# Layer 1's fast weights: 64 columns per head, exponentials with the maximum as bias, two head groups half a chunk apart

**Profile.** The page is one execution under the profiler, slowest core; times in us unless marked ns, Lnnn a source line. Parts: engine busy times, 40 slices in busy tenths (PEclk is TensorE's granted clock), DMA queues, the critical chain, the costliest instruction groups (busy, mean ns, idle before and its releaser), DMA issues. The chain is left out here.

```text
span 2641.9 us, 41249 instructions
## 1 busy us (share of the span) xinstructions
PE 2177.0 (82%) x15480; PEld 1037.7 (39%) x15480; DVE 1639.9 (62%) x3495; ACT 1063.4 (40%) x1826; POOL 539.6 (20%) x472
## 2 busy tenths in 40 slices
PE   5687788999578888883459999967999669999997
PEld 3233553444268888872222222232334312222222
DVE  4673662434359999980167666427875657777772
ACT  2244212343224343432224555532222317777766
POOL 0000100000025455532200000002777301111110
PEclk8698797999779999986777787878999759999999
DMA  2410001111200000003230000010000242122110
GB/s 69 110 38 15 6 2 73 48 48 48 72 9 2 2 2 2 2 2 112 71 82 15 10 19 11 1 55 21 17 16 12 89 109 49 47 55 49 47 43 21
DMA packets 64791, 99.15 MB, mean 38 GB/s; under 512 B 15198, under 2 KB 34424, under 8 KB 62648
## 3 DMA queue, kind: packets, MB, share of 16 engines
q1 hardware_dynamic: 59836, 84.99, 12.0%
q0 software_dynamic: 1952, 6.83, 0.7%
q10 hardware_dynamic: 2816, 4.80, 0.5%
HBM read 74.20 MB, written 22.00 MB: 36 GB/s over the span
## 5 line engine op out<-in xcount | busy, mean ns | idle before, releaser
L1765 DVE TENSOR_REDUCE l3a_mpart<-l_bank 128x1 f32<-128x512 f32 x512 | 328.7, 685 | 114.1 <-PE l_bank L1676 111.1
L1875 ACT ACTIVATE l_scratch<-l_bank 128x512 f32<-128x512 f32 x512 | 284.0, 597 | 137.3 <-PE l_bank L1815 137.3
L1875 ACT ACTIVATE f_scratch<-f_bank 128x512 f32<-128x512 f32 (+3 forms) x384 | 164.7, 491 | 157.2 <-PE f_bank L1827 111.3
L1676 PE MATMUL l_bank<-l3a_kst,l3a_qst 48*128 48x512 bf16 x512 | 165.7, 405 | 27.9 <-DMA l3a_kst<-k_parts 24.5
L1796 PE MATMUL l_bank<-l_scratch,l_v 128*32 128x512 f32 (+2 forms) x1600 | 181.2, 525 | 1.9 <-ACT l0a_o_sb L1861 1.8
L828 DVE TENSOR_TENSOR f_hidden<-f_hidden,f_gate 128x512 f32<-128x512 f32 x128 | 88.7, 693 | 144.4 <-ACT f_hidden L805 144.4
L1815 PE MATMUL l_bank<-l3a_qst,l3a_kst 50*128 50x512 bf16 x512 | 164.3, 388 | 14.6 <-ACT l_scratch L1875 12.0
L2359 POOL TENSOR_TENSOR mixer_out<-mixer_out,f_gate 128x512 f32<-128x512 f32 x64 | 81.0, 1266 | 447.1 <-ACT mixer_out L2349 447.1
L805 ACT ACTIVATE f_hidden<-f_psh,f_w 128x512 f32<-128x512 f32 x128 | 88.0, 687 | 152.1 <-PE f_psh L783 152.1
L1761 DVE CUSTOM_DVE_ANT_0 f2a_masked_out<-f_bank,const_mask_row 128x128 f32<-128x128 f32 (+3 forms) x256 | 113.4, 486 | 56.4 <-PE f_bank L1676 56.4
L1676 PE MATMUL f_bank<-f2a_kst,f2a_qst 48*128 48x512 bf16 (+3 forms) x384 | 107.9, 408 | 30.6 <-DMA f2a_kst<-k_parts 20.1
(11 more groups left out here) (544 smaller groups left out, 4344.8 us busy)
## 6 DMA issues: line engine op xcount, KB each, us to landing
f_gate<-gate_rows SPq DMA_DIRECT2D x64, 256.0 KB, 3.9
f_gate<-gate_rows SPq DMA_DIRECT2D x8, 1024.0 KB, 7.3
f_w<-in_f_w_dram SPq DMA_DIRECT2D x16, 256.0 KB, 2.9
f2m_gate<-gate_rows SPq DMA_DIRECT2D x16, 256.0 KB, 3.3
q_slices<-l0q_part SPq DMA_DIRECT2D x24, 128.0 KB
k_parts<-l0k_part SPq DMA_DIRECT2D x12, 256.0 KB, 4.1
l0a_qst<-q_slices SPq DMA_DIRECT2D x16, 192.0 KB, 4.5
l0a_kst<-k_parts SPq DMA_DIRECT2D x16, 192.0 KB, 4.7
```

Source lines behind the costliest of these rows:

```text
L1676: mm = pe.matmul(bank[:, col:col + nk], qst[u % SLOTS][half, s, p, q4 * P:(q4 + 1) * P], kst[u % SLOTS][half, 0 if shared_keys else p, k0: ...
L1765: ins = ve.tensor_reduce(mpart[n % 2][:, c, part:part + 1], bank[:, 0:nk], AX.X, ALU.max)
L1875: ac.activation(prob[g % ring][:, 1 - i % 2, i // 2, c0:c0 + w], st[e % nst][:, c0:c0 + w], ACT.Exp, scale=scale).then_inc(probs_ready, 1)
```

**Starting point.**

| what | value |
|---|---|
| time, median of 3 (lowest to highest) | 2646.04 us (2637.45 to 2658.81) |
| the profiled execution: its own time, its span | 2643.74 us, 2641.9 us |
| TensorE matmul busy in the whole span | 2177.0 us (82%) |
| VectorE busy | 1639.9 us (62%) |
| ScalarE busy | 1063.4 us (40%) |
| GpSimd busy | 539.6 us (20%) |

**Reference program.**

```python
p_q = softmax(einsum('bnhd,bDhd->bnhD', qi, W_in), axis=1)
o = einsum('bnhD,bDhd->bnhd', p_q, W_out)
p = softmax(einsum('bnhd,bDhd->bnhD', ki, W_in), axis=1)
grad_out = einsum('bnhD,bnhd->bDhd', -p, vi)
a = einsum('bDhd,bnhd->bnhD', W_out, vi)
s = sum(p * a, axis=-1, keepdims=True)
g_z = -(p * a - p * s)
grad_in = einsum('bnhd,bnhD->bDhd', ki, g_z)
W_in = wi * W_in - li * grad_in
W_out = wo * W_out - lo * grad_out
```

**Patch.** The learning weights lose their zeros: `win` and `wout` are now 64 columns per head, and each head of a pair has its own matmul of 64x64 weights on its own half of the partitions, in the scores and in the outputs. Updates and decays work on all 128 partitions at once, one instruction in place of two. VectorE no longer subtracts the maxima; it negates the 16 maxima per partition, and ScalarE takes each segment of 64 columns from PSUM by itself, with the negated maximum as bias. The tables of the four engines are new: the second group runs half a chunk behind the first, and each group has semaphores of its own. The PSUM tensors are allocated by the caller.

```diff
+PE_AT = dict(qk0=0, v0=15.1, qk1=22.3, v1=26.9, qk3=29.2, kt0=30.3, z0=30.9, qk2=32.9, vt0=34.8, kt1=35.4, z1=36, vt1=38, a0=40.4,
+             ot0=43.1, a1=44.5, pt0=45.2, go0=48.2, ot1=49, pt1=51.4, gi0=52, gi1=57.6, go1=63.1, y=64.6)
+ACT_AT = dict(Rqk0=1.4, Rv0=16.4, Rqk1=24.4, Rv1=28, Rqk3=30.5, Rqk2=34.2, exp0=36.1, exp1=40.5, Rot0=44.6, Rpt0=46, Rot1=50.5, Rpt1=52.1,
+              Ry=67.7)
+DVE_AT = dict(Rkt0=33, max0=33.6, Rkt1=36.1, Rvt0=36.8, max1=38.1, Rvt1=39.4, norm0=40.1, norm1=44.4, slope0=47.3, out0=50.2, in0=52.8,
+              slope1=53.5, in1=58.5, out1=66.5)
+POOL_AT = dict(din0=33.1, din1=38.1, dturn0=41.2, dout0=44.6, dturn1=57.9, dout1=59.3)
+FW_PERIOD = 23.51
...
+    def program(table):
+
+        due = sorted((start + FW_PERIOD * c + t, c, n) for c in range(NC) for n, t in table.items())
...
+        def outputs(c, g, bank):
...
+            for j in range(4):
+                for b in range(2):
+                    for h in range(2):
+                        r = slice(64 * h, 64 * h + 64)
+                        mm = pe.matmul(bank[r, (j * 2 + b) * 64:(j * 2 + b + 1) * 64], wout[r, 4 * g + j, b, :], prob[g][r, j, 0, b, :],
                                        start=True, stop=True, skip_group_check=True)
...
         def scores(c, g):
...
             for j in range(4):
                 for b in range(2):
-                    mm = pe.matmul(ps_z[g][:, j // 2, (j % 2) * 256:(j % 2) * 256 + 256].rearrange("p (w b n) -> p w b n", w=2, b=2)[:, :, b, :],
-                                   win[:, 4 * g + j, b, :], qk[c % 2][:, 4 * g + j, :, b, :], start=True, stop=True, skip_group_check=True)
+                    for h in range(2):
+                        r = slice(64 * h, 64 * h + 64)
+                        mm = pe.matmul(ps_z[g][r, j // 2, (j % 2) * 256:(j % 2) * 256 + 256].rearrange("p (w b n) -> p w b n", w=2, b=2)[:, :, b, :],
+                                       win[r, 4 * g + j, b, :], qk[c % 2][r, 4 * g + j, :, b, :], start=True, stop=True, skip_group_check=True)
...
         def slopes(c, g):
-            pe.wait_ge(shifted, 2 * c + g + 1)
+            pe.wait_ge(exp_done[g], c + 1)
...
+        def exponentials(c, g):
+            ac.wait_ge(shifted[g], c + 1)
+            if c:
+                ac.wait_ge(*was_made(c - 1, "ot", g))
+            for k in range(16):
+                ins = ac.activation(prob[g][:, k // 4, k // 2 % 2, k % 2, :], ps_z[g][:, k // 8, k % 8 * CH:k % 8 * CH + CH], ACT.Exp, bias=mx[g][:, k:k + 1])
+            ins.then_inc(exp_done[g], 1)
...
         def peak(c, g):
...
             chain.settle(ve)
-            ve.tensor_tensor(segments(prob[g]), ps_z[g][:, :, :].rearrange("p k (s n) -> p (k s) n", n=CH),
-                             mx[g][:, :].unsqueeze(2).broadcast_to([P, 16, CH]), ALU.subtract).then_inc(shifted, 1)
+            ve.tensor_scalar(mx[g][:, :], sm[g][:, :], -1.0, None, ALU.mult).then_inc(shifted[g], 1)
...
+        def update(w, g, grad):
+            w = w[:, 4 * g:4 * g + 4, :, :].rearrange("p a b d -> p b a d")
+            return ve.tensor_tensor(w, grad, w, ALU.add)
...
+        def decay(w, d, c, g):
+            v = w[:, 4 * g:4 * g + 4, :, :].rearrange("p a b d -> p (a b) d")
+            k = d[:, c, 4 * g:4 * g + 4, :].rearrange("p a b -> p (a b)")
+            return po.tensor_tensor(v, v, k.unsqueeze(2).broadcast_to([P, 8, F]), ALU.mult)
...
-        win, wout, wout_t = sb("win", [P, HP, 2, P]), sb("wout", [P, HP, 2, P]), sb("wout_t", [P, HP, 2, F])
+        win, wout, wout_t = (sb(n, [P, HP, 2, F]) for n in ("win", "wout", "wout_t"))
```

More of the change, by code:

```diff
@@ L2415, with fast_weights @@
 F = 64
[L2418 to L2429, removed]
+PE_AT = dict(qk0=0, v0=15.1, qk1=22.3, v1=26.9, qk3=29.2, kt0=30.3, z0=30.9, qk2=32.9, vt0=34.8, kt1=35.4, z1=36, vt1=38, a0=40.4,
[5 more added lines that the diff above has]
+POOL_AT = dict(din0=33.1, din1=38.1, dturn0=41.2, dout0=44.6, dturn1=57.9, dout1=59.3)
+MISC = ("qk", "v", "kt", "vt", "pt", "ot", "y")
+FW_PERIOD = 23.51
+LEARNING = ("a", "go", "gi", "kt", "vt", "pt", "slope", "in", "out", "Rkt", "Rvt", "Rpt")
+def fast_weights(nc, ctx, lanes, tag, xn, wqk, wv, wo, win, wout, woutT, decay_in, decay_out, rate_in, rate_out, y, ident, start, ps_z, ps_g, ps_m):
     sb = lambda name, shape: ctx.enter_context(nc.sbuf_tensor(f"{tag}_{name}", shape, F32))
     sem = lambda name: nc.alloc_semaphore(f"{tag}_{name}")
+    each = lambda name: [sem(f"{name}{g}") for g in range(2)]
     qk, vT = [sb(f"qk{i}", [P, HP, 2, 2, CH]) for i in range(2)], [sb(f"vT{i}", [P, HP, 2, CH]) for i in range(2)]
@@ L2436, in fast_weights @@
     prob, ptok = [sb(f"prob{g}", [P, 4, 2, 2, CH]) for g in range(2)], [sb(f"ptok{g}", [P, 4, 2, F]) for g in range(2)]
-    mx, sm = [sb(f"mx{g}", [P, 16]) for g in range(2)], [sb(f"sm{g}", [P, 16]) for g in range(2)]
+    mx, sm, part = [sb(f"mx{g}", [P, 16]) for g in range(2)], [sb(f"sm{g}", [P, 16]) for g in range(2)], [sb(f"part{g}", [P, 16]) for g in range(2)]
     pa, ssum = [sb(f"pa{g}", [P, 4, 2, F]) for g in range(2)], [sb(f"ssum{g}", [P, 2, 4]) for g in range(2)]
     oT = [sb(f"oT{g}", [P, 4, 2, CH]) for g in range(2)]
-    ps_z = [ctx.enter_context(nc.psum_tensor(f"{tag}_z{g}", [P, 2, 512], F32)) for g in range(2)]
@@ L2441, in fast_weights @@
[L2441 to L2445, removed]
@@ L2446, in fast_weights @@
-    win_decayed, wout_decayed, turned_decayed = sem("win_decayed"), sem("wout_decayed"), sem("turned_decayed")
-    chain = Chain(sem("chain"))
[L2449 to L2466, removed]
+    misc_ready, act_read, dve_read = sem("misc_ready"), sem("act_read"), sem("dve_read")
+    z_ready, a_ready, go_ready, gi_ready = each("z_ready"), each("a_ready"), each("go_ready"), each("gi_ready")
@@ new lines, in fast_weights @@
+    shifted, exp_done, normed, sloped = each("shifted"), each("exp_done"), each("normed"), each("sloped")
+    win_new, wout_new = each("win_new"), each("wout_new")
+    win_decayed, wout_decayed, turned_decayed = each("win_decayed"), each("wout_decayed"), each("turned_decayed")
+    chain = Chain(sem("chain"))
+    def program(table):
+        due = sorted((start + FW_PERIOD * c + t, c, n) for c in range(NC) for n, t in table.items())
+        return [(at, c, n.rstrip("0123"), int(n[-1]) if n[-1] in "0123" else 0) for at, c, n in due
+                if c + 1 < NC or n.rstrip("0123") not in LEARNING]
@@ new lines, in fast_weights @@
+    pe_steps, act_steps, dve_steps, pool_steps = (program(t) for t in (PE_AT, ACT_AT, DVE_AT, POOL_AT))
+    made = [(c, what, i) for _, c, what, i in pe_steps if what in MISC]
+    number = {x: k for k, x in enumerate(made)}
+    act_order = {x: k + 1 for k, x in enumerate((c, what[1:], i) for _, c, what, i in act_steps if what[0] == "R")}
+    dve_order = {x: k + 1 for k, x in enumerate((c, what[1:], i) for _, c, what, i in dve_steps if what[0] == "R")}
+    grads = [(c, i) for _, c, what, i in pe_steps if what == "go"]
@@ L2468, in tokens, with has_read, was_made, bank_of @@
+    def has_read(c, what, i):
+        x = (c, what, i)
+        return (dve_read, dve_order[x]) if x in dve_order else (act_read, act_order[x])
+    def was_made(c, what, i):
+        return misc_ready, number[(c, what, i)] + 1
+    def bank_of(c, what, i):
+        return ps_m[number[(c, what, i)] % len(ps_m)]
     def tokens(c):
@@ L2471, in fast_weights @@
     flat = lambda t: t.rearrange("p b n -> p (b n)")
-    def at(table, c, n):
-        return start + 16 + FW_PERIOD * c + table[n]
     @lanes.tensor.append
     def _(pe):
[L2478 to L2510, removed]
-                                       start=True, stop=True, skip_group_check=True)
[L2512 to L2516, removed]
@@ new lines, in query_keys, with values @@
+        def query_keys(c, i, bank):
+            for j in range(2):
+                for w in range(2):
+                    mm = pe.matmul(bank[:, j * 256 + w * 128:j * 256 + w * 128 + 128].rearrange("p (b n) -> p b n", b=2),
+                                   wqk[:, w, 2 * i + j, :], tokens(c), start=True, stop=True)
+            return mm
+        def values(c, i, bank):
+            for j in range(4):
+                mm = pe.matmul(bank[:, j * 128:(j + 1) * 128].rearrange("p (b n) -> p b n", b=2), wv[:, 4 * i + j, :], tokens(c), start=True, stop=True)
+            return mm
@@ new lines, in turned_keys, with turned_values @@
+        def turned_keys(c, g, bank):
+            pe.wait_ge(*has_read(c, "qk", 2 * g))
+            pe.wait_ge(*has_read(c, "qk", 2 * g + 1))
+            for j in range(4):
+                mm = pe.transpose(bank[:, j * 128:(j + 1) * 128], flat(qk[c % 2][:, 4 * g + j, 1, :, :]), ident[:, :])
+            return mm
+        def turned_values(c, g, bank):
+            pe.wait_ge(*has_read(c, "v", g))
+            for j in range(4):
+                mm = pe.transpose(bank[:, j * 128:(j + 1) * 128], flat(vT[c % 2][:, 4 * g + j, :, :]), ident[:, :])
+            return mm
```

(246 more changed lines are left out.)

19 lines of the change are left out of this document (2 added, 17 removed).

**Outcome.** New time over old: 0.9686, so faster.

The changed kernel takes 2564.85 us (median of 4 runs, 2551.78 to 2575.91), the kernel before 2646.76 us beside it: a ratio of 0.9686, 95% interval 0.962 to 0.9752. The forecast was 2588 us, range 2563 to 2614. The profiled execution took 2575.91 us, with a span of 2574.1 us. Its busy times are 2154.5 us on TensorE, 1551.0 us on VectorE, 1131.4 us on ScalarE, 419.2 us on GpSimd.

A forecast was written before the change was run, and what follows sets the result against it. VectorE was taken to bound the loop at 26.7 us per chunk; 22.6 us after the change saves 15 x 4.1 = 61 us, less about 3 us at the ends, giving 2588 us, range 2563 to 2614.

The forecast's parts named there:

- What bounded the loop: In the learning loop, VectorE was taken as the limit: busy 26.11 us of 27.00 us, 26.7 us per chunk.
- What was left on VectorE: VectorE's work per chunk after dropping two subtractions and four updates and adding two small negations: about 21 us.
- less disturbance: VectorE should be disturbed a little less by GpSimd, whose decays halve in number; no size given.
- The ring through both exponentials: Chain of a chunk's steps from group 0's update through both exponentials to two updates: 21.4 us, some 22 with handovers.
- Three limits cost each other a little: 22.6 us: In the loop, VectorE, TensorE and the chain of steps, each 21 to 22.5 us, together make 22.6 us per chunk.
- The half chunk gives back about 3 us at the ends: The half chunk between the two groups costs about 3 us of the loop's saving at its ends.
- The savings as a sum of durations: VectorE's chunk loses subtractions (2.45 us), inner-weight updates (1.37 us) and outer-weight updates (1.38 us), 5.2 us together.

**Why the prediction held in its range, and which of its steps did not.**

**The main cause.** The gain comes from VectorE's weight updates running over all 128 partitions, one instruction where there were two, in an order of work that can use it. With the changed kernel's small matmuls, its exponentials and its order kept, but updates and decays in two halves of 64 partitions, the kernel took 2638.68 us, 74 us more, and the stage 429.7 us, as long as before the change (431.9 us). With the decays alone in halves it took 2564.70 us, the time of the changed kernel (2564.85 us). Between these two runs only the updates differ: a chunk goes from 22.06 to 26.42 us where TensorE's granted clock was 1.00, and TensorE's scores wait 1.6 us per chunk for the update of the inner weights, 0.2 us without the halved updates. The order is needed as well: the changed instructions in the order of the old tables took 2626.40 us. Halved updates were not tried with whole decays, so how much of the 74 us needs both stays open.

**What bounded the loop: right.** The prediction said VectorE, at 26.7 us per chunk. Its load was 26.11 / 27 x 26.73 = 25.85 us of that.

**What was left on VectorE, "about 21 us": a little high.** It is 20.1 us. The slopes' last multiplications no longer met a decay on GpSimd and fell from 1.105 to 0.700 us, 0.8 us per chunk. The prediction expected less disturbance because the decays halve in number; that reason did not hold, as with the decays back in halves the multiplications stayed at 0.69 us. While the updates were short, neither whole nor halved decays fell on them in the new order. The Trainium skill ("SBUF — State Buffer", "Who interferes with whom") says that a VectorE instruction with two inputs in SBUF contends with a GpSimd instruction that reads SBUF. The traces agree: that multiplication takes 1.50 us behind a decay with the updates and decays in halves and 0.69 us where it meets none, while the one ahead of it, which reads one input from PSUM, stayed at 0.69 us in the kernel before, though it ran beside a decay 21 of 21 times between 780 and 1060 us.

**ScalarE and TensorE: near.** 16 exponentials were put at 3.6 us and took 3.38 us; the outputs at 1.2 to 1.4 us took 1.15, the scores at 1.6 to 2.0 us took 1.96, no less than the full-size ones (1.95), and TensorE, put at about 22 us per chunk, 21.7. The ring through both exponentials, put at some 22 us, is not what bounds the loop: VectorE waited 1.1 us for them in the whole stage. The outputs' 32 instructions on two quarters of the array need 1.15 us, the slopes' 32 on four quarters 0.69 us. The Trainium skill ("TensorEngine Tiling (Array Packing)", "Key Properties") says that different tiles can load weights and multiply in parallel; these two numbers agree.

**"Three limits cost each other a little: 22.6 us": the size was off, 22.1 us.** TensorE, busy 97.7% of a chunk, sets the pace now, and VectorE waits for it.

**"The half chunk gives back about 3 us at the ends": wrong.** From the last chunk's first maximum to the start of the last copy it was 1184.9 - 1165.6 = 19.3 us before and 1104.7 - 1085.6 = 19.1 us after. The second group does not run half a chunk behind in all its steps, as the change was described: its maxima start 4.2 us after the first group's, its slopes 5.6 us, and only the updates of its outer weights 15.6 us, of 22.2 us. So the end was not drawn out.

**The savings as a sum of durations: the step that failed.** The prediction added 2.45 + 1.37 + 1.38 us, and gave the order of work no price except as a loss. The parts don't add. The order alone, with the old instructions, made the kernel slower, 2683.36 us; the new instructions in the old order made 2626.40 us, 62 us more than the changed kernel. There VectorE waits 3.5 us and TensorE 2.3 us per chunk for the exponentials, and TensorE's granted clock was 0.94 in most chunks; a chunk at 1.00 took 25.7 us. The subtraction, counted at 2.45 us less two negations of 0.25 us, is worth 1.55 us per chunk (23.67 against 22.12; 2587.92 us with it back). The updates, counted at 2.75 us, are worth 26.42 - 22.06 = 4.36 us, with the decays in halves on both sides. Errors on either side met, so that the sum came out near is in part luck: 61 us were forecast for 15 chunks, 69 us came.

**What the sum lacked.** The halved tables of weights also shortened the wait for the router's weights, ahead of the loop, by 6.1 us (7.7 us for 13.8 us). With the 70.7 us of the stage that makes 77 us of the measured 82 us; the rest lies within the runs' spread. The range from 2563 us held the time only just.

**What to carry to other kernels.**

In these traces an instruction over 64 partitions costs as much as one over 128 (0.687 and 0.685 us for an update on VectorE, 1.040 and 1.043 us for a decay on GpSimd). So a layout whose padding splits such work in halves pays for it on the engine that bounds the loop, here more than on TensorE: updates and decays in halves cost 74 us, the full-size matmuls with the tables' zeros another 17 us (2655.89 against 2638.68 us, with the longer wait of the router in it). When an engine gets lighter, price its collisions and the order of work with it: the same instructions were worth 9 us of the stage in the old order (422.6 for 431.9 us) and 113 us in the new (361.2 for 474.4 us), with the kernel before as the old instructions in the old order. Where an order is tuned to instructions, try the pair in all four combinations before saying which half brought the gain.
